# Products without a reader in three pauses of TensorE: at the seam to mixing, in the mixing drain, and in front of the page loop

## The chip, the cores and the metric

The kernel runs on 1 core of one Trainium2 chip. A core has five engines with their own instruction queues, which meet only through semaphores: TensorE (PE, matrix products; PEld is its weight load), VectorE (DVE), ScalarE (ACT), GpSimd (POOL) and SyncE (SP, which issues most DMAs). The metric is the device time of one execution in microseconds (us), lower is better. TensorE's clock is granted at one of two levels, 1.2 GHz and 2.4 GHz; the profile writes them as 0.50 and 1.00.

## The reference, cut to what matters

Four layers follow each other over 32 x 256 tokens of width 128, each added to its input after a layer norm:

```python
x = x + norm(attention(norm(x)))           # 16 heads, causal
x = x + norm(ffn(norm(x)))                 # 128 -> 512 -> 512 -> 512 -> 128
x = x + norm(rnn(norm(x)))                 # h = tanh(x_t Wi + h Wh + b), one step after another
x = x + norm(shared(norm(x)) + routed(norm(x)))   # routed: each token goes to 1 of 32 experts
```

The recurrence has to be worked through step by step. In the routed layer, a token's expert is the largest of 32 logits, and the tokens are sorted by expert before the experts' products.

## The kernel before

The kernel has three stages, one after the other.

The **attention stage** (its own block of engine programs) treats the 32 sequences one by one and writes the result x1 to DRAM. Behind it the engines meet, and each jumps to the second block; this place is the **seam to mixing**.

The **mixing stage** treats 16 chunks of 512 tokens. `step(p, a, c, v, h, q, z, par)` is one turn of a software pipeline: in turn k, chunk k is loaded and normed (`p`), chunk k-1 has its first FFN product (`a`), chunk k-2 the two inner FFN layers and the FFN output (`c`), chunk k-3 the 16 recurrence steps (`v`), chunk k-4 the norm behind the recurrence (`h`), chunk k-5 the router, the shared expert and the placing of its rows (`q`), chunk k-6 the scatter to the sorted copy in DRAM (`z`). There are 21 turns. In turns 18, 19 and 20 no FFN work is left (`c` is None); these three turns are the **mixing drain**, and `step` has a branch of its own for them (`if c is None and q is not None`). Turn 18 still has a recurrence (`v`), turn 19 only the norm behind it (`h`), turn 20 neither.

The **page loop** (`slots`) then runs over 48 pairs of pages of 128 sorted rows each: load a page pair `xg`, turn it, multiply by the owner's gate and up weights (`wgu`), by its down weights (`wd`), norm, and scatter to the output.

No planner sets the order: each engine's program is written out by hand and runs strictly in the order written; an instruction waits for the semaphores in front of it and everything behind it on that engine waits too. On TensorE in the drain, the order of a turn is: `router_turn` (transposes of the router's normed input, L1214), `logits` (L1284), `shared(0)` (gate and up product of the shared expert's first half, L1271), in turn 18 the transposes of the recurrence's input (L1214), `recurrence_in` (L1301) and the first recurrence step, then `shared(1)` (L1271), `ranks` (L1308 to L1313), `shared_down` (L1292) and the rest of the recurrence steps (`rnn_step`, L1221); turn 18 ends with `state_turn` (L1320). In turn 18, `rnn()` puts a step between the products of `shared` and `shared_down`; the steps left over follow at the end, nine of them back to back.

Names: `main` are four PSUM banks of 128 x 512 numbers; in the drain, banks 0 and 1 are not used, banks 2 and 3 hold the shared expert's products, and the page loop takes all four. `w1_part[0]` is the rounded part of the first FFN weight, 128 x 512, split already in the attention stage and unchanged since. `xn3`, `xn4`: normed inputs of recurrence and router. `shid`: the shared expert's hidden values, made by VectorE. `pos`: the rows' places in the sorted copy.

On the other engines, the drain's order is written out as well. ScalarE makes the recurrence's tanh (L1477), the copies behind the transposes and the shared expert's tanh (L1493) and, between them, the gate (L1519). VectorE norms, makes `shid` (L1631, L1635), chooses the expert, and computes `pos` in a chain of 21 small instructions (L1716 to L1742). GpSimd makes the norms' inverse roots and issues the scatters (L1159).

At the start of mixing, the first turns have nothing for TensorE but the first FFN product of chunk 0: four rounds (m = 0 to 3) of six products of 128 x 512 (L1388 to L1391), where a round's first product waits for VectorE's last instruction of the round before (L1837).

Of the kernel before, what the change touches and what calls it, by code (L numbers as in the profile page):

```python
# [14 lines left out]
P = 128  # L15
# [30 lines left out]
def wait(eng, sem, value):  # L46

    if isinstance(value, int) and value <= 0:
        return
    eng.wait_ge(sem, value)  # L50
# [860 lines left out]
def mixing_experts(nc, early, x1_d, mix, wgu, row_buf, sorted_d, gate_up, down, sh_gate_up, sh_down, out):  # L911
# [6 lines left out]
    with ExitStack() as ctx:  # L918
# [3 lines left out]
        def ps(name, shape, dt=F32):  # L922
            return ctx.enter_context(nc.psum_tensor(name, shape, dt))
# [8 lines left out]
        w1_part, w2_part, h1_part, h2_part = (mix[n] for n in ("w1", "w2", "h1", "h2"))  # L932
# [48 lines left out]
        main = [ps(f"main{i}", [P, CHUNK]) for i in range(4)]  # L981
# [229 lines left out]
        def _(pe):  # L1211
            def turn4(src, name):
                for k in range(CT):
                    m = pe.transpose(turn[:, k * P:(k + 1) * P], src[:, k], ident[:])  # L1214
                m.then_inc(s[name], 1)

            def rnn_step(r, t):
                wait(pe, s["step"], STEPS * r + t)
                o = t * B
                prev = (t - 1) % STEPS * B  # L1220
                pe.matmul(xi[:, o:o + B], wh_sb[:], state[:, prev:prev + B], start=False, stop=(t == STEPS - 1),  # L1221
                          skip_group_check=True).then_inc(s["p_step"], 1)

            pe.wait_ge(s["const"], N_CONST)

            def step(p, a, c, v, h, q, z, par):
                slots = iter(range(STEPS))

                def rnn(n=1):
                    if v is not None:  # L1230
                        for _ in range(n):
                            t = next(slots, None)
                            if t is not None:
                                rnn_step(v, t)

                def layer(w, src, first, m):

# [24 lines left out]
                def shared(m):  # L1262

                    if m == 0:
                        wait(pe, s["h1"], HC * (min(q + 4, NC) if isinstance(q, int) else q + 4))
                    wait(pe, s["shid"], IC * q + m)
                    if isinstance(q, int) and q == 0 and m == 0:
                        pe.wait_ge(s["wsh"], 32)
                    for k, (bank, done) in enumerate(((main[2], "p_sg"), (main[3], "p_su"))):
                        o = k * I + m * P  # L1270
                        pe.matmul(bank[:, :], sgu[:, o:o + P], xn4T[:], start=True, stop=True).then_inc(s[done], 1)  # L1271
                        if c is None and m == 1:
                            rnn()

                def router_turn():
                    wait(pe, s["xn4"], q + 1)
                    wait(pe, s["hs"], min(q + 2, NC) if isinstance(q, int) else q + 2)
                    turn4(xn4[:], "p_xn4T")

                def logits():  # L1280
                    wait(pe, s["pos"], q)
                    wait(pe, s["xn4T"], q + 1)
                    for k in range(CT):
                        m_ = pe.matmul(route[:, k * E:(k + 1) * E], xn4T[:, k * P:(k + 1) * P], gate_sb[:],  # L1284
                                       start=True, stop=True)
                    m_.then_inc(s["p_logit"], 1)

                def shared_down():
                    wait(pe, s["shid"], IC * (q + 1))
                    for k in range(CT):  # L1290
                        for m in range(IC):
                            m_ = pe.matmul(main[2][:, k * P:(k + 1) * P], shid[:, m, k * P:(k + 1) * P], sd[:, m, :],  # L1292
                                           start=(m == 0), stop=(m == IC - 1))
                        if c is None and k < CT - 1:
                            rnn()
                    m_.then_inc(s["p_sd"], 1)
# [25 lines left out]

                if c is None and q is not None:
                    router_turn()
                    logits()
                    shared(0)
                    if v is not None:
                        wait(pe, s["xn3"], v + 1)
                        turn4(xn3[:], "p_xn3T")
                        recurrence_in()  # L1330
                        rnn()
                    if v is None and h is None:
                        ranks()
                    shared(1)
                    if v is not None or h is not None:
                        ranks()
                    rnn()
                    shared_down()
                    rnn(STEPS)
                    if v is not None:  # L1340
                        state_turn()
                    return
# [37 lines left out]
                for m in range(HC):  # L1380
                    if a is not None:
# [5 lines left out]
                        for w, bank, done in ((w1_part, main[2], "p_a"), (w2_part, main[3], "p_g")):  # L1387
# [4 lines left out]
                                      start=False, stop=True).then_inc(s[done], 1)  # L1392
# [20 lines left out]
                if v is not None:  # L1413
                    state_turn()

            rounds(pe, step)

            pe.wait_ge(s["wgu"], 16 * (E // 8))
# [540 lines left out]
```

## Time and profile before

| | us |
|---|---|
| median of 3 runs | 1876.61 |
| lowest, highest run | 1874.46, 1876.85 |
| the profiled execution | 1876.14 |
| its span, first to last instruction | 1874.4 |
| TensorE busy | 1692.9 (90%) |
| VectorE, GpSimd, ScalarE busy | 1332.6, 998.3, 885.9 |
| mean granted clock of TensorE | 0.966 |

The span of 1874.4 us lies 1.74 us under the execution's own time. The profile's table of 40 slices is read column by column, 46.9 us each: slices 1 to 18 are attention, slice 19 holds the seam, slices 20 to 34 mixing, slices 34 and 35 the drain, the rest the page loop. A view by stretches gives, for chosen stretches, the busy time of each engine and the granted clock. The timeline gives instructions in order of time, with the idle time ahead of each and what ended it. A row "x2" or "x4" holds several instructions merged.

### The profile page before, as it was taken

The numbers are of one execution on the slowest core, as the hardware profiler recorded it, in microseconds if no ns is written. First come the engines' busy times: TensorE is split into PE (matmuls) and PEld (weight loads), VectorE is DVE, ScalarE is ACT, GpSimd is POOL, SyncE is SP. The second block draws the span as 40 slices with busy tenths as digits, with TensorE's granted clock in tenths as the row PEclk, the third lists the DMA queues.
The fourth block names the chain that finished last, engine by engine and source line by source line (L and its number), as shares of the span: only waits on it lengthen the run. The fifth ranks groups of instructions, "written<-read, shape, count | busy, mean of one in ns | idle before, by whom it ended". The sixth has DMA issues, their size and how long they took to land.

```text
span 1874.4 us, 43412 instructions
## 1 busy us (share of the span) xinstructions
PE 1692.9 (90%) x12768; PEld 1239.1 (66%) x12768; DVE 1332.6 (71%) x4113; ACT 885.9 (47%) x1955; POOL 998.3 (53%) x1825
## 2 busy tenths in 40 slices
PE   4999999999999999985999999999999997768885
PEld 3666666666666666653778888888887885445553
DVE  6777777777777777754456777777777764657775
ACT  2555555555555555541444444444444442123332
POOL 5777667677767777761322333333333332237776
PEclk9999999999999999996999999999999999689998
DMA  1010111111011111200011000000001004234441
GB/s 40 10 48 31 51 51 51 51 51 46 30 51 51 51 51 51 79 13 29 23 57 57 29 29 29 29 28 28 31 31 34 27 28 160 79 115 126 122 114 36
DMA packets 78236, 95.72 MB, mean 51 GB/s; under 512 B 7046, under 2 KB 62995, under 8 KB 78160
## 3 DMA queue, kind: packets, MB, share of 16 engines
q1 hardware_dynamic: 70992, 77.91, 13.3%
q0 software_dynamic: 7168, 16.87, 2.5%
q8 instruction: 40, 0.66, 0.1%
q14 instruction: 36, 0.29, 0.1%
HBM read 53.14 MB, written 43.69 MB: 52 GB/s over the span
## 4 chain that ended last, share of the span: by engine, by line
PE 40%; DVE 6%; issue 3%; POOL 2%; ACT 1%; DMA 0%; DVEq 0%; POOLq 0%; ACTq 0%; SPq 0%
PE main L1245 7%; PE main L1247 6%; PE main L1254 6%; PE main L1271 3%; PE yp L1404 3%; PE xi L1221 2%; PE main L1432 2%; PE main L1388 2%; PE main L1391 2%; PE main L1389 2%; PE main L1292 1%; PE turn L1214 1%; POOL out L1204 1%; PE xi L1301 1%; PE route L1284 1%
## 5 line engine op out<-in xcount | busy, mean ns | idle before, releaser
L648 ACT ACTIVATE wgu<-score 128x384 f32<-128x384 f32 x512 | 223.1, 489 | 99.6 <-PE score L472 94.3
L317 POOL TENSOR_SCALAR_AFFINE_SELECT wgu<-wgu 128x512 f32<-128x512 f32 x256 | 163.8, 640 | 154.1 <-ACT wgu L648 145.3
L1245 PE MATMUL main<-hT_high,h_high 128*128 128x512 f32 x512 | 221.2, 432 | 0.9 <-ACT hT_high L1500 0.9
L1247 PE MATMUL main<-hT_high,h_low 128*128 128x512 f32 x512 | 201.6, 394 | 0.0
L495 PE MATMUL outp<-wgu 128*64 128x256 f32 (+1 forms) x2048 | 197.0, 335 | 0.7 <-POOL wgu L317 0.6
L495 PEld LDWEIGHTS outp<-wgu 128*64 128x64 f32 x2048 | 128.2, 137 | 58.2 <-issue 17.3
L1254 PE MATMUL main<-hT_low,h_high 128*128 128x512 f32 x512 | 137.8, 390 | 0.1
L529 PE MATMUL back<-wout,wgu 128*128 128x128 f32 x1024 | 131.8, 283 | 0.0
L790 DVE TENSOR_TENSOR wgu<-spread,wgu 128x512 f32<-128x512 f32 x128 | 87.0, 679 | 62.3 <-PE spread L515 57.2
L1432 PE MATMUL main<-wgu,xgT 128*128 x192 | 105.5, 631 | 23.4 <-DVE xgT L1875 17.1
L1831 DVE SCALAR_TENSOR_TENSOR th<-th,main 128x512 f32<-128x512 f32 x64 | 43.8, 685 | 115.3 <-ACT th L1567 115.3
L529 PEld LDWEIGHTS back<-wout,wgu 128*128 128x128 f32 x1024 | 121.8, 195 | 4.9 <-issue 4.9
L1221 PEld LDWEIGHTS xi<-state,wh_sb 128*128 128x128 f32 x512 | 93.4, 195 | 41.0 <-ACT state L1477 24.1
L658 ACT ACTIVATE wgu<-outp 128x512 f32<-128x512 f32 x128 | 76.4, 597 | 89.4 <-PE outp L495 87.4
L1477 ACT ACTIVATE state<-xi,bias 128x32 f32<-128x32 f32 x256 | 73.0, 285 | 86.5 <-PE xi L1221 85.2
L1204 POOL DMA_INDIRECT out<-res,idx x96 | 100.5, 1047 | 25.0 <-issue 25.0
L501 PE MATMUL total<-wgu,pick 128*32 128x256 f32 (+1 forms) x2048 | 111.0, 335 | 0.0
L1254 PEld LDWEIGHTS main<-hT_low,h_high 128*128 128x128 f32 x512 | 96.1, 188 | 21.8 <-DVE hT_low L1747 0.8
L1143 POOL TENSOR_TENSOR hT_low<-wgu,hT_high 128x512 fp32r<-128x512 f32 x64 | 83.0, 1298 | 48.9 <-ACT wgu L1487 48.8
L666 ACT ACTIVATE wgu<-back 128x512 f32<-128x512 f32 x128 | 76.4, 597 | 64.1 <-PE back L544 62.6
L1245 PEld LDWEIGHTS main<-hT_high,h_high 128*128 128x128 f32 x512 | 97.0, 189 | 13.3 <-ACT hT_high L1500 1.4
L1247 PEld LDWEIGHTS main<-hT_high,h_low 128*128 128x128 f32 x512 | 97.1, 190 | 12.2 <-issue 0.2
(270 smaller groups left out, 4212.0 us busy)
## 6 DMA issues: line engine op xcount, KB each, us to landing
sorted_d<-row_buf SPq DMA_DIRECT2D x26, 772.0 KB, 3.7
xg<-sorted_d SPq DMA_DIRECT2D x48, 386.0 KB, 3.2
wgu<-in_gate_up SPq DMA_DIRECT2D x4, 2048.0 KB, 8.6
xa<-in_x SPq DMA_DIRECT2D x32, 128.0 KB, 3.5
xr<-in_x SPq DMA_DIRECT2D x32, 128.0 KB, 3.2
x_d<-x SPq DMA_DIRECT2D x32, 128.0 KB, 1.9
x1c<-x_d SPq DMA_DIRECT2D x16, 256.0 KB, 2.8
x1v<-x_d SPq DMA_DIRECT2D x16, 256.0 KB, 2.8
```

The lines of the kernel that those rows point to most:

```text
L317: pool.affine_select(out=blocks, in_=blocks, compare_op=ALU.is_ge, fill=0.0, base=0, pattern=[[0, 4], [1, P]], channel_multiplier=-1).then ...
L495: m = pe.matmul(outp[DV * i:DV * (i + 1), p % 2, k * P:T], val[par][:, k, h, :], weights(h, k), start=(k == 0), stop=(k == 1), tile_positi ...
L501: m = pe.matmul(total[AUG * j:AUG * (j + 1), k * P:T], pick[:, g, :], weights(GH * g + j, k), start=(g == 0 and k == 0), stop=(g == GROUPS ...
L529: m = pe.matmul(back[:, i * P:(i + 1) * P], onT[1 - par][:, c, i * P:(i + 1) * P], wout[:, c, :], start=(c == 0 and i == 0), stop=(c == PA ...
L648: act.activation(prob[:, h // 2 % (RING // 2), :, h % 2, :], score[h % BANKS][:, 0:SC].rearrange("p (c q) -> p c q", q=P), ACT.Exp).then_i ...
L790: dve.tensor_tensor(o, spread[:], o, ALU.mult).then_inc(s["onT"], 1)
L1204: pool.indirect_dma_start(out=out_rows[:, :], out_offset=bass.IndirectOffsetOnAxis(ap=idx[k][:, n:n + 1], axis=0), in_=res[k][:, n, :], in ...
L1221: pe.matmul(xi[:, o:o + B], wh_sb[:], state[:, prev:prev + B], start=False, stop=(t == STEPS - 1), skip_group_check=True).then_inc(s["p_st ...
L1245: pe.matmul(main[m % 2][:, :], w[0][:, k, m * P:(m + 1) * P], src[0][:, k, :], start=(k == 0), stop=False)
L1247: pe.matmul(main[m % 2][:, :], w[1][:, k, m * P:(m + 1) * P], src[0][:, k, :], start=False, stop=False)
L1254: mm = pe.matmul(main[m % 2][:, :], w[0][:, k, m * P:(m + 1) * P], src[1][:, k, :], start=False, stop=(k == HC - 1))
L1432: pe.matmul(main[2 * (r % 2) + i][:, :], xgT[r % 2][:, i * P:(i + 1) * P], wgu[:, bass.ds(e, 1), :].rearrange("p o i -> p (o i)"), start=T ...
```

## The change

`keep_busy(n)` issues n products of 128 x 512 (stationary: a 128 x 128 part of `w1_part[0]`; moving: all of it) into PSUM bank `main[0]`. Nothing waits for them, they wait for nothing, and nobody reads the bank. They are issued at seven places: 16 ahead of TensorE's first wait of the mixing block; one behind each of the 16 recurrence steps of turn 18; 8 ahead of the wait for `xn3` in turn 18; 2 behind `router_turn` in turn 19 and 6 in turn 20; 3 ahead of `shared_down` in turns 19 and 20; and 36 behind `shared_down` in turn 20, which is in front of the page loop. That is 90 products in all. Other engines' programs are unchanged.

```diff
+            def keep_busy(n):
+                for _ in range(n):
+                    pe.matmul(main[0][:, :], w1_part[0][:, 0:P], w1_part[0][:, :], start=True, stop=True)
+
+            keep_busy(16)
             pe.wait_ge(s["const"], N_CONST)
...
                             if t is not None:
                                 rnn_step(v, t)
+                                if c is None:
+                                    keep_busy(1)
...
                 if c is None and q is not None:
                     router_turn()
+                    if v is None:
+                        keep_busy(6 if h is None else 2)
                     logits()
                     shared(0)
                     if v is not None:
+                        keep_busy(8)
                         wait(pe, s["xn3"], v + 1)
                         turn4(xn3[:], "p_xn3T")
                         recurrence_in()
...
                     rnn()
+                    if v is None:
+                        keep_busy(3)
                     shared_down()
                     rnn(STEPS)
+                    if v is None and h is None:
+                        keep_busy(36)
                     if v is not None:
                         state_turn()
                     return
```

TensorE at the seam, before (L1210 is the jump into the mixing block, L1214 the first transposes):

```order
L1210 UNCONDITIONAL_BRANCH
L1214 MATMUL turn<-ident,xn 128x128 x4
L1388 MATMUL main<-xn2T_high,w_high 128x512
L1389 MATMUL main<-xn2T_high,w_low 128x512
L1391 MATMUL main<-xn2T_low,w_high 128x512
```

and with the change (L1226 is `keep_busy`; L1402, L1403 and L1405 are the old L1388, L1389 and L1391):

```order
L1210 UNCONDITIONAL_BRANCH
L1226 MATMUL main<-w_high 128x512 x16
L1214 MATMUL turn<-ident,xn 128x128 x4
L1402 MATMUL main<-xn2T_high,w_high 128x512
L1403 MATMUL main<-xn2T_high,w_low 128x512
L1405 MATMUL main<-xn2T_low,w_high 128x512
```

Sixteen products now stand between the jump and the first transposes.

TensorE in the first half of turn 18, before (L1284 logits, L1271 shared expert, L1301 the recurrence's input product, L1221 recurrence steps):

```order
L1284 MATMUL route<-gate_sb,xn4T 128x32 x4
L1271 MATMUL main<-xn4T,sgu 128x512 x2
L1214 MATMUL turn<-ident,xn 128x128 x4
L1301 MATMUL xi<-xn3T,wi_sb 128x512
L1221 MATMUL xi<-state,wh_sb 128x32
L1271 MATMUL main<-xn4T,sgu 128x512
L1221 MATMUL xi<-state,wh_sb 128x32
L1271 MATMUL main<-xn4T,sgu 128x512
L1221 MATMUL xi<-state,wh_sb 128x32
```

and with the change (L1291, L1278 and L1308 are the old L1284, L1271 and L1301):

```order
L1291 MATMUL route<-gate_sb,xn4T 128x32 x4
L1278 MATMUL main<-xn4T,sgu 128x512 x2
L1226 MATMUL main<-w_high 128x512 x8
L1214 MATMUL turn<-ident,xn 128x128 x4
L1308 MATMUL xi<-xn3T,wi_sb 128x512
L1221 MATMUL xi<-state,wh_sb 128x32
L1226 MATMUL main<-w_high 128x512
L1278 MATMUL main<-xn4T,sgu 128x512
L1221 MATMUL xi<-state,wh_sb 128x32
L1226 MATMUL main<-w_high 128x512
L1278 MATMUL main<-xn4T,sgu 128x512
L1221 MATMUL xi<-state,wh_sb 128x32
```

Eight products stand ahead of the transposes, and one behind each recurrence step.

TensorE at the end of turn 20, before (L1292 is `shared_down`, L1457 the first transposes of the page loop):

```order
L1271 MATMUL main<-xn4T,sgu 128x512 x2
L1292 MATMUL main<-sd,shid 128x128 x8
L1457 MATMUL turn<-ident,xg 128x128 x2
L1423 TENSOR_LOAD xg
L1423 ISA x2
```

and with the change (L1278, L1299 and L1471 are the old L1271, L1292 and L1457):

```order
L1278 MATMUL main<-xn4T,sgu 128x512 x2
L1226 MATMUL main<-w_high 128x512 x3
L1299 MATMUL main<-sd,shid 128x128 x8
L1226 MATMUL main<-w_high 128x512 x36
L1471 MATMUL turn<-ident,xg 128x128 x2
```

Three products stand ahead of `shared_down` and 36 between it and the page loop.

## Rows read from the trace of the kernel before

**Rows 1.** The page: its span; TensorE's busy tenths and granted clock in 40 slices.

```profile
span 1874.4 us, 43412 instructions
...
PE   4999999999999999985999999999999997768885
...
PEclk9999999999999999996999999999999999689998
```

**Rows 2.** Stretches: length, then PE, PEld, DVE, ACT, POOL busy; clock, DMA share, GB/s.

```profile
871.50:884.60 13.10, 9.87 (x22) 6.07 (x22) 4.86 (x8) 3.70 (x6) 0.00 (x0) 0.50 0.16 50
...
1581.00:1587.80 6.80, 5.25 (x12) 2.78 (x12) 3.55 (x11) 0.88 (x2) 3.74 (x4) 0.50 1.05 388
...
1599.60:1608.90 9.30, 6.20 (x20) 4.72 (x20) 3.31 (x13) 2.30 (x9) 3.95 (x4) 0.50 0.24 87
...
1622.00:1628.80 6.80, 2.49 (x20) 2.25 (x20) 6.08 (x25) 1.09 (x2) 0.00 (x0) 1.00 0.00 1
...
1635.70:1641.60 5.90, 4.10 (x23) 2.54 (x20) 4.91 (x21) 0.61 (x2) 0.00 (x0) 1.00 0.06 23
...
1645.90:1654.50 8.60, 0.00 (x0) 0.00 (x0) 0.00 (x0) 0.00 (x0) 2.87 (x3) 0.50 0.49 167
1654.50:1659.50 5.00, 4.29 (x8) 2.01 (x9) 1.18 (x3) 0.38 (x1) 0.00 (x0) 0.50 0.99 330
```

**Rows 3.** Timeline, seam: start, duration, engine, line; in brackets idle before and releaser.

```profile
864.65 7.24 SPq L1086 DMA_DIRECT2D x1c<-x_d  x2
...
871.65 1.09 PE L1214 MATMUL turn<-ident,xn 128*128 128x128 f32 x4 [13.38 <-DVE xn L1616]
...
877.49 0.79 PE L1388 MATMUL main<-xn2T_high,w_high 128*128 128x512 f32 x1 [1.07 <-DVE wgu L1837]
...
878.08 0.63 PE L1389 MATMUL main<-xn2T_high,w_low 128*128 128x512 f32 x1
...
878.51 0.63 PE L1391 MATMUL main<-xn2T_low,w_high 128*128 128x512 f32 x1
...
880.68 0.75 DVE L1837 SCALAR_TENSOR_TENSOR wgu<-main,sc_prod,th 128x512 f32<-128x512 f32 x1
...
885.49 0.50 PE L1388 MATMUL main<-xn2T_high,w_high 128*128 128x512 f32 x1 [1.07 <-DVE wgu L1837]
...
888.00 0.75 DVE L1837 SCALAR_TENSOR_TENSOR wgu<-main,sc_prod,th 128x512 f32<-128x512 f32 x1
...
896.55 1.08 PE L1254 MATMUL main<-hT_low,h_high 128*128 128x512 f32 x4
```

**Rows 4.** Timeline, TensorE in turn 18, and two recurrence steps of turn 17.

```profile
1560.14 0.41 PE L1221 MATMUL xi<-state,wh_sb 128*128 128x32 f32 x2 [0.81 <-ACT state L1477]
...
1560.93 0.40 PE L1221 MATMUL xi<-state,wh_sb 128*128 128x32 f32 x2
...
1576.00 1.96 PE L1271 MATMUL main<-xn4T,sgu 128*128 128x512 f32 x4
1581.87 1.11 PE L1214 MATMUL turn<-ident,xn 128*128 128x128 f32 x4 [3.90 <-DVE xn L1616]
1583.67 2.07 PE L1301 MATMUL xi<-xn3T,wi_sb 128*128 128x512 f32 x2 [0.69 <-ACT xn3T L1510]
...
1593.71 1.23 PE L1292 MATMUL main<-sd,shid 128*128 128x128 f32 x4 [3.77 <-DVE shid L1635]
...
1595.01 1.20 PE L1292 MATMUL main<-sd,shid 128*128 128x128 f32 x4
...
1606.73 0.64 PE L1221 MATMUL xi<-state,wh_sb 128*128 128x32 f32 x2 [0.38 <-ACT state L1477]
```

**Rows 5.** Timeline, TensorE in turn 20 and at the start of the page loop.

```profile
1629.90 1.91 PE L1284 MATMUL route<-gate_sb,xn4T 128*128 128x32 f32 x8 [3.87 <-DVE pos_i L1742]
1631.63 3.76 PE L1271 MATMUL main<-xn4T,sgu 128*128 128x512 f32 x4
...
1654.60 0.66 PE L1457 MATMUL turn<-ident,xg 128*128 128x128 f32 x2 [13.05 <-DMA xg<-sorted_d]
```

## The prediction, made before the changed kernel was timed

> **What bounds the kernel now.** I read the page's 40 slices first. TensorE is busy nine tenths or more almost everywhere in attention and mixing, but three places stand out in the granted clock: slice 19 (the seam), and slices 35 and 36 (the drain and the front of the page loop) [rows 1]. Then I read the stretches: from 871.5 to 884.6, from 1581.0 to 1587.8, from 1599.6 to 1608.9 and from 1645.9 to 1659.5 the clock is granted at 0.50, that is 1.2 GHz, and TensorE works at half speed whenever it does work [rows 2]. Last I read the timeline of each of these places for the idle time in brackets: what does TensorE wait for, and is its own speed on the path? In all of them the work goes in a circle: TensorE, then ScalarE or VectorE, then TensorE again. So a faster TensorE shortens only its own share of the circle, and the extra products can lie in the rest of it. What is saved at the seam stays saved, since TensorE is the bound through the mixing that follows (nine tenths busy in every slice from 20 to 33 [rows 1]). What is saved in the drain moves the page loop as a whole.
>
> The question for every term is therefore the same: does TensorE's clock stand at 2.4 GHz when the real products come? Rows show both answers. It is 1.00 from 1622.0 to 1628.8 and from 1635.7 to 1641.6, with TensorE busy only 2.49 of 6.80 us and 4.10 of 5.90 us [rows 2]; so pauses of a us or two need not cost it. It is 0.50 behind the pause of 3.90 us at 1581.87, at the products behind the pause of 3.87 us at 1629.90, and behind 13.05 us at 1654.60 [rows 2, 5].
>
> **The change part by part.** One extra product is one of 128 x 512 in the rounded format. At 1.2 GHz such products start 0.43 us apart (878.08 to 878.51); at 2.4 GHz four of them take 1.08 us, at most 0.27 each, and half of 0.43 is 0.215; I take 0.23 [rows 3].
>
> *Seam, 16 products.* TensorE's own arrival in the block is not shown; SyncE leaves the same meeting point at 864.65, and TensorE's first real work is at 871.65 after waiting 13.38 us for VectorE [rows 3]. Even all at 1.2 GHz, 16 x 0.43 = 6.9 us end at 871.5 to 871.6, so they delay nothing by more than 0.1 us. If the clock is up by then and stays up: the transposes take half of 1.09, minus 0.5. A round from its first product to VectorE's last instruction takes 3.19 us at 1.2 GHz (877.49 to 880.68) and 2.51 at 2.4 GHz (885.49 to 888.00), minus 0.68 [rows 3]; rounds 1 and 2 gain that, round 0, whose third product also waits for VectorE's low part, I put at 0.4, and round 3 ran at 2.4 GHz already. Together minus 2.3 us. The other end is plus 0.1: the clock comes up late or falls again within the rounds, where TensorE pauses for 1.07 us and more. I take minus 1.8, near the full gain, because the two stretches at 1.00 with long idle shares speak for it.
>
> *Turn 18, first half, 8 + 3 products.* The eight lie in the pause of 3.90 us ahead of 1581.87: 1.8 us at 0.23, 3.4 at 0.43, hidden either way [rows 4]. If the clock is held, the transposes (1.11), the recurrence's product (2.07) and the first product of `shared(1)` (about 1.9, half of a row of 3.76 [rows 5], against 0.98, half of 1.96) gain 0.55 + 1.0 + 0.9 = 2.45 [rows 4]. Two extra products now stand between them and cost 2 x 0.23, which leaves minus 2.0; if the clock is not held they cost 2 x 0.43 = plus 0.9. Queued behind them are the recurrence steps, and with these ScalarE's gate, on which VectorE waits before it makes `shid`. I take minus 1.0, the middle leaning to the gain.
>
> *Turn 18, `shared_down` and nine steps.* Ahead of `shared_down` TensorE waits 3.77 us for `shid`, with one extra product in it, so I expect 1.2 GHz there again. Its four groups with a step each come 1.30 us apart (1593.71 to 1595.01) and have no pause [rows 4]: three extra products cost 3 x 0.43 = plus 1.3 at 1.2 GHz; at 2.4 GHz each group would take about 0.65 + 0.23, four of them minus 1.7. I take plus 0.6, near the first, since the clock can rise only on the way. A step at the end takes 0.64 + 0.38 = 1.02 us, against 0.79 in turn 17 (1560.14 to 1560.93) [rows 4]. An extra product at 2.4 GHz fits the pause of 0.38; nine steps gain at most 2.1. At 1.2 GHz with its weight load open it takes 0.59 (877.49 to 878.08 [rows 3]), 0.21 over the pause, plus 1.9 for nine. I take minus 0.6, three steps' worth. Turn 18 as a whole: minus 1.0.
>
> *Turn 19, 2 + 3 products.* At best the transposes and half of the shared expert's products gain as in turn 18, 0.55 + 0.9, and some of the rest, minus 1.8; VectorE's norm chain covers the remainder. At worst two products of 0.43 lie open, plus 0.9. I take minus 0.5.
>
> *Turn 20, 6 + 3 products.* Six take 1.4 to 2.6 us of the pause of 3.87 us and are hidden [rows 5]. If the clock is held, the logits (1.91) and the first shared product (3.76) halve: minus 2.8 [rows 5]. They are on the path, as `shid`, the ranks and `pos` follow from them. But 1.3 to 2.5 us of idle time stay open behind the six, so I take 0.4 of it, minus 1.1; the lower end is 0. The three ahead of `shared_down` take 0.7 us at 2.4 GHz, and from 1635.7 to 1641.6 TensorE idles for 1.8 us at that clock [rows 2]: nothing.
>
> *Front of the page loop, 36 products.* TensorE waits 13.05 us there for pages that come through GpSimd's scatter and a DMA [rows 5]. At the clock of 1.00 that stands before it [rows 2], 36 x 0.23 = 8.3 us, and some 4.8 us of pause stay open, longer than the pauses behind which the clock stood at 0.50. So I count nothing here. The ends: 4.29 us of busy time until 1659.5 [rows 2] halve, minus 2.1; or all 36 run at 1.2 GHz, 15.5 us, plus 2.4.
>
> **Sum:** -1.8 - 1.0 - 0.5 - 1.1 + 0 = -4.4 us. The profiled execution took 1876.14 us, 0.47 under the median 1876.61. So 1876.14 - 4.4 + 0.47 = 1872.2 us. All terms at their good ends give -14.8, 1861.8 us; all at their bad ends about +7.5, 1884.1 us.
>
> **The rivals.**
>
> *The clock barely holds.* Every pause that keeps an open rest loses it again; the seam gives half, the drain returns in `shared_down` what it gains elsewhere. For it: the clock stood at 0.50 after 3.77, 3.87 and 3.90 us, and the extra products leave over 1 us open in each. -1.0 us, 1875.6 us.
>
> *The extra products themselves are late (slower).* In turn 18 and in front of the pages they run at 1.2 GHz and are longer than the pauses: 2 x 0.43 + 1.3 + 1.9 + 0.9 + 2.4 = +7.4 us, about 1884 us. It decides from the point where a step's distance grows beyond 1.02 us. For it: from 1599.6 to 1608.9 TensorE was busy two thirds of the time and the clock stayed at 0.50 [rows 2]. Against it: the dense work at the front of the pages (4.29 of 5.00 us at 0.50) is followed by slices at nine tenths of the full clock [rows 1, 2], and 36 products in a row are such work.
>
> *The clock holds throughout*, at nearly all good ends: -12 us, 1864.6 us. Against it: the open pauses above.
>
> *A stretch at 1.2 GHz costs half its length.* The five stretches at 0.50 in rows 2 are 42.8 us long together; half is 21.4 us, 1855 us. Against it: at the seam 3.19 us of a round are only 0.68 shorter at 2.4 GHz [rows 3], since VectorE and ScalarE keep their times. The Trainium skill prices it so: in "TensorE: Matmul & The Clock Gate", Terms, the penalty is about the throttled time times the share of pulses withheld. By that rule this would be the result; the rows of the round speak against it here.
>
> **How the numbers follow.** About 0.2% (3.75 us) is what a measurement of this kernel can tell from no change, so faster means below 1872.9 us. The forecast gets 0.59, with its own range 1869.5 to 1874.5, some two thirds of it below 1872.9; the clock barely holding 0.27, nearly all within; late extra products 0.05; holding throughout 0.08; half its length 0.01. Faster: 0.40 + 0.08 + 0.01 and a little of the rival, 0.51; slower 0.05; the same 0.44. The range goes from 1867.5, which leaves out most of the case that holds throughout, to 1877.5, which leaves out the late products.
>
> **What would show it.** At the seam: 16 products from about 864.7 ending before 871.6, granted clock 1.00 from the transposes on, rounds that take 2.5 instead of 3.2 us from first product to VectorE's last instruction. In turn 18: transposes of about 0.6 us behind `xn3`, then 0.50 again at `shared_down`, and step distances between 0.79 and 1.02. In turn 20: the logits' row partly at 1.1 us. In front of the pages: 36 products of some 8 us, then 0.50 at the first transposes. The prediction is wrong if the step distance exceeds 1.02, if the first page's transposes are not waiting for a DMA any more but for TensorE, or if the clock stands at 1.00 through the drain.

## The result, and the profile after

| | before | after |
|---|---|---|
| median us (20 runs each) | 1874.73 | 1871.56 |
| lowest, highest | 1870.94, 1876.85 | 1867.32, 1873.87 |
| ratio, 95% interval | | 0.9982 [0.9975, 0.9988] |
| profiled execution, its span | 1876.14, 1874.4 | 1872.66, 1870.9 |
| mean granted clock | 0.966 | 0.977 |

The change makes the kernel 3.2 us faster (2.2 to 4.7). That is 0.18%, a hair under the 0.2% from which the prediction speaks of faster; by its own measure the outcome is "the same", to which it gave 0.44, against 0.51 for faster. The time of 1871.56 us lies 0.6 under the forecast of 1872.2, but that closeness is partly luck, as two errors offset each other. The start was 1.9 us too high: two of the three runs of before shown ahead of the prediction (median 1876.61) are the two slowest of the twenty. And the drop of 4.4 was 1.2 us too large.

The page of after, the same three lines as [rows 1]:

```profile
span 1870.9 us, 43592 instructions
...
PE   4999999999999999986999999999999998788885
...
PEclk9999999999999999987999999999999999899998
```

In slices 35 and 36 the granted clock goes from 6 and 8 tenths to 8 and 9. In slice 19, the seam, it goes only from 6 to 7; slice 18, where nothing was changed, goes from 9 to 8. The stretches of after, with the columns of [rows 2]:

```profile
865.70:871.10 5.40, 5.40 (x13) 4.24 (x14) 1.25 (x8) 0.00 (x0) 2.71 (x17) 0.50 0.18 52
871.30:877.90 6.60, 3.60 (x15) 1.96 (x14) 3.25 (x7) 1.28 (x2) 0.07 (x1) 1.00 0.31 99
878.10:884.80 6.70, 5.23 (x12) 3.12 (x10) 2.85 (x5) 2.41 (x4) 0.00 (x0) 0.50 0.00 0
1584.70:1587.90 3.20, 3.20 (x9) 2.07 (x8) 0.49 (x2) 0.81 (x3) 1.06 (x2) 0.50 1.03 397
1594.90:1598.20 3.30, 3.30 (x15) 3.11 (x15) 3.02 (x16) 0.58 (x3) 1.12 (x2) 0.50 1.00 341
1598.30:1605.00 6.70, 5.88 (x28) 3.46 (x27) 4.42 (x19) 2.72 (x9) 2.05 (x3) 1.00 0.41 147
1605.10:1615.20 10.10, 9.30 (x25) 5.56 (x25) 5.00 (x22) 2.08 (x4) 4.27 (x6) 0.50 0.16 60
1615.40:1628.80 13.40, 8.46 (x57) 6.08 (x58) 10.64 (x43) 1.80 (x5) 1.05 (x1) 1.00 0.00 1
1629.00:1632.30 3.30, 2.89 (x18) 1.13 (x17) 2.51 (x8) 0.60 (x1) 2.69 (x3) 0.50 0.48 179
1632.40:1649.30 16.90, 12.74 (x59) 9.54 (x59) 6.89 (x30) 2.48 (x3) 3.89 (x5) 1.00 0.20 71
1649.50:1656.20 6.70, 4.98 (x10) 2.34 (x11) 1.18 (x3) 0.46 (x2) 0.00 (x0) 0.50 0.90 308
```

The long stretches at 0.50 of before are broken up: the clock comes up at 871.2, falls at 878.0, comes up at 884.8, and from the drain to 1656.2 it changes level ten more times (the five stretches at 0.50 from 1584.7 on). Timeline of after at the seam, as in [rows 3]:

```profile
865.65 7.26 SPq L1086 DMA_DIRECT2D x1c<-x_d  x2
865.69 6.45 PE L1226 MATMUL main<-w_high 128*128 128x512 f32 x16 [6.42 <-PEq L64]
872.67 0.63 PE L1214 MATMUL turn<-ident,xn 128*128 128x128 f32 x4 [0.53 <-DVE xn L1630]
874.05 0.50 PE L1402 MATMUL main<-xn2T_high,w_high 128*128 128x512 f32 x1 [0.75 <-ACT xn2T_high L1566]
...
877.71 0.56 PE L1402 MATMUL main<-xn2T_high,w_high 128*128 128x512 f32 x1 [1.67 <-DVE wgu L1851]
...
881.48 0.80 PE L1402 MATMUL main<-xn2T_high,w_high 128*128 128x512 f32 x1 [1.08 <-DVE wgu L1851]
...
885.48 0.50 PE L1402 MATMUL main<-xn2T_high,w_high 128*128 128x512 f32 x1 [1.07 <-DVE wgu L1851]
...
888.00 0.75 DVE L1851 SCALAR_TENSOR_TENSOR wgu<-main,sc_prod,th 128x512 f32<-128x512 f32 x1
```

The wait of 13.38 us ahead of the first transposes [rows 3] is down to 0.53, and the transposes take 0.63 instead of 1.09. Counted from the row of SyncE, round 1 begins at 12.06 (before 12.84), round 3 at 19.83 (before 20.84), and VectorE's last instruction starts at 22.35 (before 23.35). So round 0 and the transposes gained 0.8 us, round 1 gained 0.2, and round 2 nothing: the clock fell at 878.0, just after round 1 began. Timeline of TensorE through drain and front of the pages, as in [rows 4] and [rows 5]:

```profile
1577.80 2.42 PE L1226 MATMUL main<-w_high 128*128 128x512 f32 x8
1582.28 0.66 PE L1214 MATMUL turn<-ident,xn 128*128 128x128 f32 x4 [2.06 <-DVE xn L1630]
1583.62 1.17 PE L1308 MATMUL xi<-xn3T,wi_sb 128*128 128x512 f32 x2 [0.69 <-ACT xn3T L1524]
...
1593.72 0.71 PE L1299 MATMUL main<-sd,shid 128*128 128x128 f32 x4 [3.33 <-DVE shid L1649]
...
1594.73 0.97 PE L1299 MATMUL main<-sd,shid 128*128 128x128 f32 x4
...
1596.36 1.05 PE L1299 MATMUL main<-sd,shid 128*128 128x128 f32 x4
...
1600.40 0.41 PE L1221 MATMUL xi<-state,wh_sb 128*128 128x32 f32 x2
...
1601.19 0.41 PE L1221 MATMUL xi<-state,wh_sb 128*128 128x32 f32 x2
...
1627.34 1.08 PE L1291 MATMUL route<-gate_sb,xn4T 128*128 128x32 f32 x8 [2.48 <-DVE pos_i L1756]
1628.26 3.10 PE L1278 MATMUL main<-xn4T,sgu 128*128 128x512 f32 x4
...
1637.37 8.43 PE L1226 MATMUL main<-w_high 128*128 128x512 f32 x36
1650.61 0.66 PE L1471 MATMUL turn<-ident,xg 128*128 128x128 f32 x2 [4.81 <-DMA xg<-sorted_d]
```

The recurrence's input product takes 1.17 us (2.07 before), the steps are 0.79 apart (1.02 before), the logits take 1.08 (1.91 before). The groups of `shared_down` begin 1.01 and then 1.63 apart (1.30 before): the first still at 2.4 GHz, the next at 1.2 with an extra product in each.

Cutting both spans at the same instructions gives the account of the 3.5 us between them:

| stretch | before us | after us | difference | forecast |
|---|---|---|---|---|
| start to SyncE's row at the seam | 864.65 | 865.65 | +1.0 | not touched |
| to VectorE's last instruction of round 3 | 23.35 | 22.35 | -1.0 | -1.8 |
| mixing, to `state_turn` ahead of turn 18 | 684.33 | 684.73 | +0.4 | 0 |
| turn 18, to `state_turn` at its end | 35.42 | 33.41 | -2.0 | -1.0 |
| turn 19, to the logits of turn 20 | 22.15 | 21.20 | -0.95 | -0.5 |
| turn 20, to the pages' first transposes | 24.70 | 23.27 | -1.4 | -1.1 |
| pages, to the end | 219.8 | 220.3 | +0.5 | 0 |

The first, third and last rows differ by 0.4 to 1.0 us with nothing changed in them. That is the grain of one pair of executions, and no single term under about a microsecond can be read from it alone. Means over several profiles stand further down.

### The profile page after: what moved, and what is told of

It is laid out like the page before. It is cut to its first block, busy times and chain, and to the rows that moved or that the text cites. A ratio compares the mean times of both kernels' runs of the same rounds, so it can differ in the third digit from the quotient of the medians.

```text
span 1870.9 us, 43592 instructions
## 1 busy us (share of the span) xinstructions
PE 1710.3 (91%) x12858; PEld 1251.1 (67%) x12858; DVE 1333.0 (71%) x4113; ACT 886.8 (47%) x1955; POOL 1001.6 (54%) x1825
## 4 chain that ended last, share of the span: by engine, by line
PE 40%; DVE 6%; issue 3%; POOL 2%; ACT 1%; DMA 0%; DVEq 0%; POOLq 0%; ACTq 0%; SPq 0%
PE main L1252 7%; PE main L1254 6%; PE main L1261 6%; PE yp L1418 3%; PE main L1278 3%; PE xi L1221 2%; PE main L1446 2%; PE main L1402 2%; PE main L1405 2%; PE main L1403 2%; PE main L1299 1%; POOL out L1204 1%; PE turn L1214 1%; PE xi L1308 1%; PE route L1291 1%
## 5 line engine op out<-in xcount | busy, mean ns | idle before, releaser
L1221 PEld LDWEIGHTS xi<-state,wh_sb 128*128 128x128 f32 x512 | 91.4, 190 | 39.4 <-ACT state L1491 22.3
```

## The experiments

The theory was that a term is worth TensorE's own share of the circle, and only where the clock stands at 2.4 GHz when the real products come, which the rest of the pause left open behind the extra products decides. The rivals were that the gain is taken back further on, that the extra products help by something other than the clock, and that they cost time of their own. Each ratio is to the kernel before on the same chip, where its median was 1875.0 us (35 runs) for the first four kernels, 1876.2 (29 runs) for the next four and 1874.4 (21 runs) for the last three; the ratio on record is not always the quotient of the medians.

**One part alone, four kernels.** Each keeps one of the groups of calls and drops the others: the seam's 16; turn 18's; those of turns 19 and 20 without the 36; the 36.

`only_seam`:

```diff
-                                if c is None:
-                                    keep_busy(1)
...
-                    if v is None:
-                        keep_busy(6 if h is None else 2)
...
-                        keep_busy(8)
...
-                    if v is None:
-                        keep_busy(3)
...
-                    if v is None and h is None:
-                        keep_busy(36)
```

> Only the 16 products at the seam; the 74 of drain and page front are taken out. Theory (a part gains where the granted clock stands at 1.00 under the real products, and each part keeps its gain): about 1.0 us of the 3.2, as in the profile of the changed kernel, where one round of four ran at 2.4 GHz; 1873.7 us. Rival (mixing, bound by TensorE for 680 us, takes a head start back, since VectorE or a DMA sets the pace there): 0, 1874.7 us.

`only_t18`:

```diff
-            keep_busy(16)
...
-                        keep_busy(6 if h is None else 2)
...
-                        keep_busy(3)
...
-                        keep_busy(36)
```

> Only the products of turn 18: 8 ahead of the wait for the recurrence's input and 1 behind each of 16 steps. Theory: minus 1 to minus 2 us, steps at the end 0.79 us apart for some of the nine, state_turn about 1.6 us earlier after the seam's place. Rival (the products within shared_down cost what the rest gains): 0.

`only_t1920`:

```diff
-            keep_busy(16)
...
-                                    keep_busy(1)
...
-                        keep_busy(8)
...
-                        keep_busy(36)
```

> Only the products of turns 19 and 20: 2 + 3 and 6 + 3. Theory: about minus 1 to minus 1.5 us, and less than in the profile of the changed kernel (2.3 us over both turns), as part of that came from the clock being up already when turn 19 began. Rival (they gain all of it by themselves): minus 2.3 us.

`only_front`:

```diff
-            keep_busy(16)
...
-                                    keep_busy(1)
...
-                        keep_busy(6 if h is None else 2)
...
-                        keep_busy(8)
...
-                        keep_busy(3)
```

> Only the 36 products in front of the page loop. Theory: nothing (within 0.5 us of before): they end some 4.8 us ahead of the pages, and the clock is at 0.50 when the pages come. Rival (they bring the clock up earlier within the first pages): minus 1 to minus 2 us.

| kernel | median us (12 runs) | ratio, 95% |
|---|---|---|
| only_seam | 1874.69 | 1.0007 [0.9997, 1.0016] |
| only_t18 | 1872.83 | 0.9992 [0.9984, 1.0001] |
| only_t1920 | 1873.15 | 0.9989 [0.9979, 0.9999] |
| only_front | 1874.56 | 0.9999 [0.9989, 1.0010] |

The four differences add up to -0.13%, the whole change has -0.18%. The intervals, some 0.2% wide each, do not tell these apart: that fits parts that add, but does not show it. Only the part in turns 19 and 20 excludes 1 by itself, and its 2.1 us lie between the theory (1 to 1.5) and the rival (2.3), so it decides nothing between them. Turn 18, at 1.5 us, and the front, at nothing, came out as expected, though the interval of turn 18 holds 1. The seam did not: its gain by time is at most 0.6 us, the low end of its interval, where 1.0 was expected, although in its profile the clock held through all four rounds. Timeline of `only_seam`, the first products of rounds 1 and 2:

```profile
877.60 0.50 PE L1393 MATMUL main<-xn2T_high,w_high 128*128 128x512 f32 x1 [1.66 <-DVE wgu L1842]
...
880.91 0.50 PE L1393 MATMUL main<-xn2T_high,w_high 128*128 128x512 f32 x1 [1.66 <-DVE wgu L1842]
```

The rounds are 3.31 apart and the products are at 2.4 GHz, where the same 16 products in after lost the clock. And the profile of `only_front`, which has nothing at the seam, shows the fast rounds as well:

```profile
870.06 1.09 PE L1214 MATMUL turn<-ident,xn 128*128 128x128 f32 x4 [13.37 <-DVE xn L1622]
...
875.90 0.50 PE L1394 MATMUL main<-xn2T_high,w_high 128*128 128x512 f32 x1 [1.08 <-DVE wgu L1843]
...
879.22 0.50 PE L1394 MATMUL main<-xn2T_high,w_high 128*128 128x512 f32 x1 [1.66 <-DVE wgu L1843]
```

The clock came up at 875.4 without any extra product, between round 0 and round 1, and stayed. So what the clock does at the seam differs from one execution to the next, with and without the 16. From SyncE's row to VectorE's last instruction of round 3, the profiles of four kernels without products there (`before`, `only_t18`, `only_t1920`, `only_front`) took 23.35, 22.99, 23.15 and 21.98 us (mean 22.9), those of five with just the 16 there (`after`, `only_seam`, `front54`, `gap12`, `front90`) 22.35, 21.64, 22.56, 21.91 and 21.73 (mean 22.0): 0.8 us, not 1.8. `thin`, further down, has only narrow products there and took 21.96, with rounds 3.31 apart; counted among those without, it brings the difference to 0.6. What each profile with the 16 shares is the transposes at 0.63 us, against 1.09 in each without. Behind the seam, mixing took 684.1 to 684.7 us in these nine profiles, with means of 684.3 without and 684.4 with the 16, so what is gained at the seam is not taken back there.

**More products where a rest stayed open, four kernels.** 54 instead of 36 in front of the pages:

```diff
-                        keep_busy(36)
+                        keep_busy(54)
```

> The changed kernel with 54 instead of 36 products in front of the page loop: at 0.23 us they last 12.4 of the 13.2 us between the last real product and the pages. Theory (36 gave nothing because some 4.8 us of pause were left open): the clock is at 1.00 when the pages come, the first transposes take 0.38 instead of 0.66 and the first page product 1.0 instead of 2.07; about 2 us under the changed kernel, 1869.5 us. Rival (the first pages are paced by DMA and VectorE): no difference to the changed kernel. A third: some of the 54 run at 1.2 GHz and the pages wait for TensorE, 1 us slower than the changed kernel.

1871.73 us (11 runs), 0.9979 [0.9971, 0.9988]. Timeline of TensorE there:

```profile
1635.26 12.52 PE L1226 MATMUL main<-w_high 128*128 128x512 f32 x54
1648.62 0.41 PE L1471 MATMUL turn<-ident,xg 128*128 128x128 f32 x2 [0.85 <-DMA xg<-sorted_d]
```

The pause left open is 0.85 us instead of 4.81, the transposes take 0.41 instead of 0.66, and from there to the end it is 218.4 us instead of 220.3. Over all profiles, the pages take 219.5 to 220.3 us (mean 219.8) in the nine whose transposes take 0.66, and 218.1 to 218.4 in the three whose clock stays up there (`front54`, `front90`, `filled2`): 1.6 us. The mechanism is shown; the time (0.9979 against 0.9982) is too coarse to confirm or deny 1.6 us.

Twelve products ahead of `shared_down` in turn 18, which had only the one of a step:

```diff
-                    if v is None:
-                        keep_busy(3)
+                    keep_busy(3 if v is None else 12)
```

> The changed kernel with 12 more products ahead of shared_down in turn 18, in the pause of 3.33 us that was left open there (2.75 us at 0.23). Theory: the clock is 1.00 throughout shared_down and most of the steps, the four groups take about 3.5 us instead of 4.5 to 6.6, turn 19 begins about 2 us earlier; 2 us under the changed kernel, 1869.5 us. Rival (VectorE's norm chain behind shid bounds turn 18 anyway): no difference to the changed kernel.

1870.28 us (12 runs), 0.9972 [0.9964, 0.9981]: 1.9 us under after as expected, but the intervals overlap. Timeline of `shared_down` in turn 18:

```profile
1591.79 0.71 PE L1299 MATMUL main<-sd,shid 128*128 128x128 f32 x4 [0.58 <-DVE shid L1648]
...
1592.79 0.61 PE L1299 MATMUL main<-sd,shid 128*128 128x128 f32 x4
...
1593.69 0.61 PE L1299 MATMUL main<-sd,shid 128*128 128x128 f32 x4
```

With 0.58 instead of 3.33 us left open, the groups come 1.00 and 0.90 apart, with an extra product in each: less than the 1.30 of before without one [rows 4]. From the start of the groups to the step behind the last, it is 3.24 us, against 4.87 to 6.14 in the five profiles with the same products elsewhere in turn 18 and not these twelve. From `state_turn` ahead of turn 18 to the pages' transposes this profile has 75.64 us, after 77.88, before 82.27; but `rounds3`, with the drain of after, has 75.79, so that total alone proves little.

The clock fell later instead, at 1598.4, in the steps, and there no rest as long as the ones above stands ahead of it: TensorE idles 0.07 us from a step's extra product to the next step. It is so in every profile with one product behind each step: the fall lies among the last nine steps at 1605.0 in after, 1602.1 in `only_t18` and `rounds3`, 1599.5 in `front54` and `front90`. So the rest left open is not the whole rule; a step with one product behind it did not hold the clock either. The next kernel but one puts two there.

Three products behind each of the first three rounds at the seam:

```diff
+                    if a is not None and c is None and m < HC - 1:
+                        keep_busy(3)
```

> The changed kernel with 3 more products behind the first product group of each of the first three rounds of mixing. Theory (the clock fell again within the rounds for lack of products): all four rounds 3.31 us apart, 1.1 us under the profile of the changed kernel, in the mean of runs 0.5 to 1 us. Rival (a head start at the seam is taken back during mixing): no difference in the time although the rounds are 3.31 apart.

1872.61 us (11 runs), 0.9979 [0.9970, 0.9988]. The rounds are 3.31 to 3.33 apart from the first on; in the three profiles with filled rounds the stretch takes 22.12, 21.69 and 21.64 us (mean 21.8), so 0.2 beyond the 16 alone. In time that is nothing to be seen. All three together, and two products behind each of the last nine steps:

```diff
-                                    keep_busy(1)
+                                    keep_busy(1 if t < 7 else 2)
...
-                    if v is None:
-                        keep_busy(3)
+                    keep_busy(3 if v is None else 12)
...
-                        keep_busy(36)
+                        keep_busy(54)
...
+                    if a is not None and c is None and m < HC - 1:
+                        keep_busy(3)
```

> All three together, and 2 products instead of 1 behind each of the nine last steps of turn 18. Theory (each open pause costs for itself, the gains add): -2 - 2 - 0.7 and up to -1 for the steps, 5 to 6 us under the changed kernel, about 1866 us, and the granted clock at 1.00 from the seam's products to the end of mixing and through the drain. Rival (some other chain takes over): 1869 us or more.

1867.85 us (5 runs), 0.9955 [0.9940, 0.9969], 5.1 us under after, as the theory had it. The clock stayed up through the nine steps with two products each (1.00 from 1589.0 to 1612.8). The profiled execution was the slowest of the five, 1873.22 us, and shows what is still lost. Timeline of its logits of turn 20 and of the pages' transposes:

```profile
1626.22 1.72 PE L1291 MATMUL route<-gate_sb,xn4T 128*128 128x32 f32 x8 [2.48 <-DVE pos_i L1757]
...
1652.01 0.41 PE L1472 MATMUL turn<-ident,xg 128*128 128x128 f32 x2 [1.58 <-DMA xg<-sorted_d]
```

The clock fell at 1626.5, just behind the first of these pauses, at 1653.8 behind the second, and at 1582.1 behind one of 2.06 us in turn 18. These rests were filled next; a fourth fall, at 1612.8 in a pause of 3.33 us in turn 19, was left.

**Clock or something else, and where too much begins, three kernels.** All 90 products, but 32 columns wide:

```diff
-pe.matmul(main[0][:, :], w1_part[0][:, 0:P], w1_part[0][:, :], start=True, stop=True)
+pe.matmul(main[0][:, 0:B], w1_part[0][:, 0:P], w1_part[0][:, 0:B], start=True, stop=True)
```

> The changed kernel's 90 extra products at the same places, but with 32 columns instead of 512 each, so that each occupies the array for a sixteenth of the time. Theory (the gain comes from the clock, which work of the array holds up): as the kernel before, ratio 1.000; granted clock at the seam and in the drain as before. Rival (what counts is that instructions are there: queue and weight loads kept going): as the changed kernel, 0.998.

1876.31 us (11 runs), 1.0014 [1.0005, 1.0023]: slower by 2.6 us. The stretch from turn 18 to turn 19, and the timeline of `shared_down`:

```profile
1578.70:1616.00 37.30, 29.93 (x110) 22.30 (x110) 20.12 (x86) 8.05 (x23) 11.80 (x15) 0.50 0.54 193
```

```profile
1592.00 1.23 PE L1299 MATMUL main<-sd,shid 128*128 128x128 f32 x4 [3.33 <-DVE shid L1649]
...
1593.31 0.37 PE L1226 MATMUL main<-w_high 128*128 128x32 f32 x1
1593.52 1.20 PE L1299 MATMUL main<-sd,shid 128*128 128x128 f32 x4
```

In turn 18, then, the clock stays at 0.50 throughout, so the same instructions in the same places without their columns bring no clock and no gain there. (At the seam it came up, as in `only_front`, which had none; so `thin` settles nothing there.) Each narrow product still costs: the groups are 1.52 apart, 0.22 more than before. From `state_turn` ahead of turn 18 to the pages' transposes it is 83.41 us against 82.27, 1.14 of the 2.6; where the rest is, one profile does not tell.

90 products in front of the pages:

```diff
-                        keep_busy(36)
+                        keep_busy(90)
```

> The changed kernel with 90 instead of 36 products in front of the page loop: 90 x 0.23 = 20.8 us in a pause of 13.2 us. Theory: the pages wait 7.6 us for TensorE, and the clock is up when they come (about 2 us back): 5.5 us slower than the changed kernel, about 1877 us or a ratio of 1.0012 to the kernel before. Rival (the page loop is paced by GpSimd and DMA and makes the late start good): as the changed kernel.

1875.43 us (11 runs), 1.0008 [0.9999, 1.0017], 0.26% or 4.9 us above after. Timeline:

```profile
1635.12 20.68 PE L1226 MATMUL main<-w_high 128*128 128x512 f32 x90
1655.64 0.38 PE L1471 MATMUL turn<-ident,xg 128*128 128x128 f32 x2
```

No wait stands ahead of the transposes: the pages wait for TensorE. A product too many costs its 0.23 us at once. Worked out: 54 more by 0.23 are 12.4 us, less the rest of 4.8, less the 1.6 that the pages gain at 2.4 GHz, 6.0; the 4.9 agree within the intervals. Last, the rests that `filled` had left (the diff is to `filled`):

```diff
-                        keep_busy(6 if h is None else 2)
+                        keep_busy(11 if h is None else 2)
...
-                        keep_busy(8)
+                        keep_busy(14)
...
-                    keep_busy(3 if v is None else 12)
+                    keep_busy(3 if v is None else 13)
...
-                        keep_busy(54)
+                        keep_busy(58)
```

> The version with all pauses filled, filled further: 14 instead of 8 ahead of the recurrence's input in turn 18, 13 instead of 12 ahead of shared_down, 11 instead of 6 ahead of the logits of turn 20, 58 instead of 54 in front of the pages; two products behind each of the last nine steps. Theory (what is left open of each pause decides whether the clock is still up): another 0.5 to 1.5 us under the version filled before, ratio to the kernel before 0.9945 to 0.995. Rival (full pauses make real work late where the clock has fallen all the same): no better, 0.9955 or above.

1863.51 us (5 runs, 1862.0 to 1865.01), 0.9943 [0.9930, 0.9957], 10.7 us faster than before and the best version. Its interval overlaps that of `filled`, so that the last fillings helped is likely, not shown. Its stretches:

```profile
1572.00:1610.40 38.40, 31.25 (x164) 21.43 (x165) 26.67 (x114) 9.24 (x25) 15.24 (x20) 1.00 0.71 260
1610.60:1613.80 3.20, 3.20 (x20) 1.67 (x18) 2.41 (x12) 0.69 (x2) 0.00 (x0) 0.50 0.00 0
1614.00:1650.00 36.00, 31.96 (x161) 23.27 (x161) 18.56 (x70) 6.18 (x12) 7.78 (x8) 1.00 0.32 111
```

The whole drain but 3.2 us is at 2.4 GHz. From `state_turn` ahead of turn 18 to the pages' transposes it takes 72.86 us. What is late next stands in its timeline in turn 19:

```profile
1609.56 2.90 PE L1278 MATMUL main<-xn4T,sgu 128*128 128x512 f32 x4 [3.32 <-DVE shid L1650]
```

TensorE waits there for VectorE's chain, and the one fall of the clock follows.

## Why the prediction came out as it did

**What bounds these places** held: the transposes, logits and steps shorten nearly to the sizes that the rows of before gave for 2.4 GHz, and the circle around them by less. `thin` shows for turn 18 that the cause is the clock and not the presence of instructions. One pair of profiles is too coarse for the terms, but the experiments left several profiles with and without the products of each place, those of the change and no others (`thin`, `filled` and `filled2` are left out throughout, `gap12`, `rounds3` and `front90` where their further products lie):

| stretch | without its products | with them | difference of means | forecast |
|---|---|---|---|---|
| seam, to VectorE's last of round 3 | 22.0 to 23.4, 4 profiles | 21.6 to 22.6, 5 profiles | -0.8 | -1.8 |
| turn 18, to `state_turn` | 33.9 to 35.6, 4 profiles | 32.0 to 33.8, 5 profiles | -1.6 | -1.0 |
| turn 19, to the logits of turn 20 | 20.9 to 22.2, 4 profiles | 20.9 to 21.2, 6 profiles | -0.5 | -0.5 |
| turn 20, to the pages' transposes | 23.9 to 24.8, 4 profiles | 22.8 to 23.6, 5 profiles | -1.2 | -1.1 |
| pages, with 36 in front | 219.7 to 219.8, 4 profiles | 219.8 to 220.3, 4 profiles | +0.2 | 0 |

Only in turns 18 (by 0.2 us) and 20 do the two ranges lie apart. The means add up to about -4 us, within the 2.2 to 4.7 us measured by time.

**Seam, the step that failed.** "I take minus 1.8, near the full gain, because the two stretches at 1.00 with long idle shares speak for it." The pair of profiles gives -1.0, the means over nine profiles -0.8, and `only_seam` at most -0.6 by time. In the pair, the transposes and round 0 gained 0.8 of the 0.9 forecast; rounds 1 and 2 gained 0.2 of the 1.4 counted. The fault was in the evidence: a stretch at 1.00 with little work in it says that the clock stood, not that it outlives what follows. The one from 1622.0 to 1628.8 in [rows 2] ended in the fall ahead of the logits of [rows 5]; I read the stretch and not its end. Nor did I think that before itself might hold the clock there in some executions, as `only_front` did without any product: what is already there can't be gained. Which share of the executions does is not settled by these profiles.

**Turn 18**, forecast -1.0, came out at -2.0 in the pair and -1.6 in the mean, and its three parts were mis-sized. In after, the clock fell at 1584.6, within the recurrence's first step; it was up again at `shared_down` and fell there, and it rose at 1598.2, in time for seven of nine steps at 0.79. So the part from the transposes to `shared_down` gained 0.4 where I had 1.0, `shared_down` cost nothing where I had +0.6, and the steps gained 1.6 instead of 0.6. In three other profiles with the same products (`only_t18`, `front54`, `front90`) the clock held through the first part and was down at `shared_down`: -2.0 (9.80 us for 11.84), which is the forecast's good end, +1.3 (6.14 for 4.86), its price at 1.2 GHz, and -0.9. For these two parts the ends read from rows were right; the middles that I took for want of a row erred in both directions and partly offset each other.

**Turn 20**, -1.4 in the pair and -1.2 in the mean for -1.1: the logits at 1.08 are the mechanism as forecast.

**Turn 19**, -0.95 and -0.5 for -0.5: the number fits, the mechanism does not. The forecast counted on the transposes and the first shared products; these stayed at 1.2 GHz in after (1.09 us, and 3.76 for the first half of the shared expert). What gained was the shared expert's second half, as the clock rose at 1615.3 and not, as in before, at 1621.9. Timeline of that row before, then after:

```profile
1617.75 3.78 PE L1271 MATMUL main<-xn4T,sgu 128*128 128x512 f32 x4 [0.78 <-DVE shid L1635]
```

```profile
1616.14 1.98 PE L1278 MATMUL main<-xn4T,sgu 128*128 128x512 f32 x4 [0.78 <-DVE shid L1649]
```

`only_front` and `only_t18`, which have no extra product in turn 19, show the same: the clock rose 8.5 and 9.4 us behind `state_turn` (after 9.1, before 14.2), and the turn took 20.93 and 21.19 us. So it is not shown that the products of turn 19 bring anything. By time turns 19 and 20 together give -2.1 us (`only_t1920`: 0.11% of 1875, with an interval of 0.2 to 3.9).

**Front of the pages**: 36 products in 8.43 us, a rest of 4.81 open, the transposes at 0.66, so nothing, as forecast (8.3, 4.8, nothing). `front54` shows that the rest was the reason.

**The rivals.** That the clock barely holds (-1.0 us) lies outside the interval of 2.2 to 4.7, but its picture is partly right: the rests of 2.06 and 3.33 us in turn 18, of 2.48 in turn 20 and of 4.81 in front of the pages still lost the clock, but in after the first three did so only 1 to 2.5 us into the work behind them, so that the first real products still ran at 2.4 GHz. Late extra products did not come about: the last steps of after are 0.78 to 1.03 apart, those of before 1.01 to 1.07; `front90` and `thin` are what they would have looked like. That the clock holds nearly throughout needed the 64 further products of `filled2`, and gave 10.7 us there, not far from the 12 that I had put on it.

That a stretch at 1.2 GHz costs half its length is refuted by size. The mean clock rose from 0.60 to 0.74 between 864 and 890 us and from 0.67 to 0.84 between 1572 and 1660, together 0.14 x 26 + 0.17 x 88 = 18.6 us of full-speed time regained; the kernel gained 3.2. That is the penalty of the Trainium skill, "TensorE: Matmul & The Clock Gate", Terms, throttled time times the share withheld. No run here agrees with it: in `filled2`, whose clock was 0.89 and 0.98 in the same two stretches, 34.8 us were regained and 10.7 gained. The rule prices the engine's time, and here most of that time lay beside waits on other engines and, in front of the pages, on a DMA.

**The chances.** The forecast's lower time rested on a start of 1876.61, 1.9 us over the median of twenty runs. With spreads of 6 us between the runs of one kernel, three runs were a weak base, and a drop near 0.2% could fall on either side of the bound: the time of 1871.56 lies under the 1872.9 set for faster, the drop of 0.18% under the 0.2%.

## What to carry to other kernels

Products without a reader pay by how little of a pause they leave open, where rows show that the next real products are on the path: here 90 that left 2 to 5 us open gave 3.2 us, and some 60 more in the open rests, all together, brought it to 10.7. Short real products with short pauses, as the recurrence steps, needed filling too: one product behind each did not hold the clock, two did. Size the filling from the timeline's idle time and the product's distance at the clock that stands there, and stop short: what goes beyond the pause costs its full length, as `front90` shows. Price the gain by the real instructions on the path that become faster, not by the time spent at the lower clock, and read a term from several profiles before believing it.

## What was not expected of the hardware

- The length of a pause alone does not tell whether the clock falls. In `only_seam` it stood at 1.00 over pauses of 1.66 us in every round; in after, with the same instructions, it fell 0.3 us behind one of 1.67.
- The clock at a place differs between executions even where nothing was changed ahead of it: `only_front` had rounds 3.32 and 3.31 apart at the seam where before took 8.00 us for the same two [rows 3]. Runs of one kernel spread over 6 us, and one profile is one draw.
- A product of 32 columns with its weight load at 1.2 GHz lengthened a group of `shared_down` from 1.30 to 1.52 us, by 0.22, more than half of the 0.40 that one of 512 columns added there (1.70 apart in `only_t18`).
- One 512-column product behind each recurrence step, with TensorE idle 0.07 us at a time, did not keep the clock at 2.4 GHz through the last nine steps in any of six profiles; two behind each did in both (`filled`, `filled2`).
